# First-pair products on VectorE, x loads on two queues, and GpSimd work moved in an attention and expert kernel

### Which function is being tuned?

```python
h = conv(sign(x), sign(kernel), taps=3) + bias          # 248 tokens x 64
h = (h - moving_mean) * rsqrt(moving_var + eps) + beta
z = layernorm(h)
q, k, v = heads(z @ w_qkv.T + b_qkv)                    # 8 heads of 8
qgr, kgr = qr(q).Q, qr(k).Q                             # orthogonal columns, per head
dots = q @ k.T
a = concat([dots * scale, dots**2 * riem_scale, (qgr @ kgr.T)**2 * grassman_scale])
a = softmax(conv1x1(batchnorm(a)))                      # 24 maps -> 8 heads
h = h + proj(a @ v)
g = gelu-layer(layernorm(h) @ W1 + b1); probs = softmax(g @ Wg + bg)
h = h + probs[best] * (g @ Wd[best] + bd[best])         # the best of 8 experts
```

### What was edited?

The x of a pair is loaded with two neighbouring time steps to a row (1,024 bytes in place of 512), pairs 0 and 2 from SyncE's queue, 1 and 3 from ScalarE's; `ident` and the masks get a pack of their own, and the pack `weights` is issued last on ScalarE's queue. In the prologue VectorE makes the four products of the first pair's q and k straight from PSUM, between steps of its eliminations, from several PSUM banks. GpSimd's low part of `qs` waits for the end of the orthogonalization, and its three `fkl` subtractions for the pieces. The fills of `mbl`, `oc` and `vx` go to the first stage, and the expert bias is split in two fp32r parts (ScalarE, GpSimd) there instead of three bf16 parts in the prologue. Cut to its core:

```diff
 PACKS = {
-    "urgent": (("ident", 128), ("chan", 4 * C), ("kconv", TAPS * C)),
-    "weights": (("wqk", 4 * C), ("qk_bias", 4 * C), ("bmask", H), ("dmask", D), ("eye8", D * D)),
+    "masks": (("ident", 128), ("bmask", H), ("dmask", D), ("eye8", D * D)),
+    "urgent": (("chan", 4 * C), ("kconv", TAPS * C)),
+    "weights": (("wqk", 4 * C), ("qk_bias", 4 * C)),
...
+            def load_x(eng, p):
+                eng.dma_start(xt[:, p].rearrange("p (b t) c -> p b (t c)", b=2),
+                              x[2 * p:2 * p + 2].rearrange("b (p t) c -> p b (t c)", t=2)).then_inc(x_in[p], 16)
...
-                    for p in range(NP):
-                        sp.dma_start(xt[:, p], x[2 * p:2 * p + 2].rearrange("b (t p) c -> p (b t) c", p=XT)
-                                     ).then_inc(x_in[p], 16)
+                    for p in range(0, NP, 2):
+                        load_x(sp, p)
                     for pack in ("halved", "late"):
...
-                    for pack in ("urgent", "weights"):
+                    for pack in ("urgent", "masks"):
                         act.dma_start(packed[pack][:], packs[pack]).then_inc(loaded[pack], 16)
+                    for p in range(1, NP, 2):
+                        load_x(act, p)
+                    act.dma_start(packed["weights"][:], packs["weights"]).then_inc(loaded["weights"], 16)
...
+                            nc.scalar.copy(y_parts[:], cst["y_bias"][0:Y_LOW + 1]).then_inc(act_hi, 1)
...
+                            subtract(y_parts[at], cst["y_bias"][at], y_parts[at].bitcast(F32))
...
-                            pe.matmul(dst, ones3[:], y_parts[:, lo:hi], start=True, stop=False)
+                            pe.matmul(dst, ones2[:], y_parts[:, lo:hi], start=True, stop=False)
...
+        FIRST_BANKS = {T_Q2: 0, T_Q3: 1, T_K1: 3, T_K3: 0, T_G1: 3, T_G2: 0, T_G3: 1}
...
                     def prologue():
-                        link(gp.tensor_copy(y_parts[:], y_bias))
-                        link(gp.tensor_tensor(y_f[mid:], y_bias[mid:], y_parts[mid:], ALU.subtract))
-                        link(gp.tensor_copy(y_parts[mid:], y_f[mid:]))
-                        link(gp.tensor_tensor(y_f[bottom:], y_f[bottom:], y_parts[bottom:], ALU.subtract))
...
-                        product(2, fq[:, 0, 0, :], q2_raw, qa[:])
-                        product(3, fq[:, 0, 1, :], q3_raw, qa[:])
-                        pool.wait_ge(tile2_ready[T_Q1], 1)
-                        pool.wait_ge(pool_made, 2)
+                        pool.wait_ge(spread_ready, 2)
+                        pool.wait_ge(qs_high, 1)
                         gp.tensor_tensor(qs[C:], qa[C:], qs[C:].bitcast(F32), ALU.subtract).then_inc(qs_ready, 1)
                         pool.wait_ge(qs_ready, 1)
-                        product(5, kx[:, 1], k2_raw, ka)
-                        product(6, k3_made, k3_raw, ka)
-                        low_k(0, 2, kx[:, 0])
-                        low_k(1, 0, kx[:, 1])
-                        low_k(2, 1, k3_made)
+                        pool.wait_ge(piece_ready, 12)
+                        for n, ft in ((0, 2), (1, 0), (2, 1)):
+                            pool.wait_ge(kh_ready, n + 1)
+                            gp.tensor_tensor(fkl[:, 0, ft, :], kx[:, n], fkh[:, 0, ft, :].bitcast(F32), ALU.subtract
+                                             ).then_inc(kl_ready, 1)
...
+                        def first_product(k):
+                            n = PROLOGUE.index(k)
+                            dst, src, bias = {T_Q2: (fq[:, 0, 0, :], qa[:], 1), T_Q3: (fq[:, 0, 1, :], qa[:], 2),
+                                              T_K2: (kx[:, 1, :], ka, FT + 1), T_K3: (kx[:, 2, :], ka, FT + 2)}[k]
+                            dve.wait_ge(side_ready, n + 1)
+                            dve.wait_ge(side_free, n)
+                            nv.scalar_tensor_tensor(out=dst, in0=ps[:, side_bank(k, 0), 0:PW], scalar=fb[:, bias:bias + 1],
+                                                    in1=src, op0=ALU.add, op1=ALU.mult).then_inc(side_free, 1)
...
                         for d in range(D - 1):
                             n = D - 1 - d
+                            if d == 4:
+                                first_product(T_Q2)
+                            if d == 6:
+                                first_product(T_Q3)
...
                         for d in range(D):
                             n = D - 1 - d
+                            if d == 1:
+                                first_product(T_K2)
+                            if d == 4:
+                                first_product(T_K3)
```

More of the change, by code:

```diff
@@ L49 @@
 PART_END = PART_ROWS[-1] + 1
+Y_LOW = 64
 def audio_tower(nc, x, packs, out):
@@ L75, in hold @@
                 at += n
-        for pack in ("urgent", "weights", "late"):
+        for pack in ("masks", "late"):
             hold(pack)
@@ L95, in audio_tower @@
         wll = sb("wll", [128, 2, E + E * C], F32R)
-        y_parts = sb("y_parts", [PART_END, E + E * C], BF16)
-        ones3 = sb("ones3", [PART_END, NT], BF16)
+        y_parts = sb("y_parts", [Y_LOW + 1, E + E * C], F32R)
+        ones2 = sb("ones2", [Y_LOW + 1, NT], F32R)
+        mbl = sb("mbl", [128, 2, 6, C], F32R)
+        oc = sb("oc", [C + 1, PW])
+        vx = sb("vx", [NT, 2, 4, H, VW])
         zh = sb("zh", [128, NP, N], F32R)
@@ L131, in audio_tower @@
         with ExitStack() as st:
-            hold("halved", st)
+            for pack in ("urgent", "weights", "halved"):
+                hold(pack, st)
             aff = sb("aff", [NT, 2, C], stack=st)
+            ones3 = sb("ones3", [PART_END, NT], BF16, stack=st)
             kc = sb("kc", [CIN, TAPS * C], stack=st)
@@ L176, in audio_tower @@
             KQ_DONE, OFFSET_DONE, EARLY_DONE = 2, 5, 6
-            HI_WQK, HI_WF, HI_W1, HI_WALL = range(1, 5)
+            HI_WQK, HI_WF, HI_W1, HI_WALL, HI_Y = range(1, 6)
             POOL_ZEROS_DONE, POOL_OFFSET_DONE, POOL_WQK_DONE = 2, 7, 8
+            def load_x(eng, p):
+                eng.dma_start(xt[:, p].rearrange("p (b t) c -> p b (t c)", b=2),
+                              x[2 * p:2 * p + 2].rearrange("b (p t) c -> p b (t c)", t=2)).then_inc(x_in[p], 16)
             def pipeline(parts):
@@ L203, in _ @@
                 def _(pe):
-                    pe.wait_ge(loaded["urgent"], 16)
+                    pe.wait_ge(loaded["masks"], 16)
                     def turn_x(p):
@@ L329, in subtract @@
                         link(gp.tensor_tensor(dst, a, b, ALU.subtract))
+                    for n, (tile, value) in enumerate(((mbl[C:].bitcast(F32), 0.0), (oc[C:C + 1, :], 1.0),
+                                                       (vx[:, :, :, :, D:VW], 1.0), (ones2[:].bitcast(F32), 0.0),
+                                                       (ones2[0:1].bitcast(F32), 1.0), (ones2[Y_LOW:].bitcast(F32), 1.0))):
+                        gp.memset(tile, value).then_inc(pool_filled, 1)
+                        pool.wait_ge(pool_filled, n + 1)
                     link(gp.memset(wlo[C:, :].bitcast(F32), 0.0))
@@ L359, in low_weights @@
                             subtract(wll[:], wl, wlh[:].bitcast(F32))
+                        if p == 2:
+                            pool.wait_ge(act_hi, HI_Y)
+                            at = slice(Y_LOW, Y_LOW + 1)
+                            subtract(y_parts[at], cst["y_bias"][at], y_parts[at].bitcast(F32))
                     pipeline(((0, norm), (3, low_weights)))
@@ L395, in signs @@
                             assert early[0] == EARLY_DONE, early[0]
-                        nv.tensor_scalar(xs[:, p, :], ps[:, X_BANK + p, 0:2 * TIN], 0.0, 0.5, ALU.is_ge, ALU.subtract
-                                         ).then_inc(xs_ready, 1)
+                        nv.tensor_scalar(xs[:, p, :].rearrange("c (b n t) -> c b t n", b=2, t=2),
+                                         ps[:, X_BANK + p, 0:2 * TIN].rearrange("c (b t n) -> c b t n", b=2, t=2),
+                                         0.0, 0.5, ALU.is_ge, ALU.subtract).then_inc(xs_ready, 1)
                     def norms(p):
@@ L524, in audio_tower @@
             mbh = sb("mbh", [128, 2, 6, C], F32R, stack=st)
-            mbl = sb("mbl", [128, 2, 6, C], F32R, stack=st)
             fq = sb("fq", [128, 2, FT, PW], stack=st)
@@ L537, in audio_tower @@
             ebias = sb("ebias", [NT, 2, UH], stack=st)
-            vx = sb("vx", [NT, 2, 4, H, VW], stack=st)
             oT = sb("oT", [128, 2, 2, PW], stack=st)
@@ L541, in audio_tower @@
             otok = sb("otok", [NT, 4, C], stack=st)
-            oc = sb("oc", [C + 1, PW], stack=st)
             hn = sb("hn", [NT, 4, C], stack=st)
@@ L560, in audio_tower @@
                 sem("b_step"), sem("b_sqrt"), sem("spread_ready"), sem("m_ready"), sem("m_split"))
-            y_f = prob[0:PART_END].rearrange("p a o n -> p (a o n)")[:, 0:E + E * C]
-            y_split = sem("y_split")
```

(83 more changed lines are left out.)

### What does the profiler show before the change?

The page is one execution under the profiler, slowest core; times in us unless marked ns, Lnnn a source line. Parts: engine busy times, 40 slices in busy tenths (PEclk is TensorE's granted clock), DMA queues, the critical chain, the costliest instruction groups (busy, mean ns, idle before and its releaser), DMA issues.

```text
span 367.0 us, 6630 instructions; the slowest of 8 cores (362.3 to 367.0 us)
## 1 busy us (share of the span) xinstructions
PE 292.7 (80%) x2388; PEld 264.1 (72%) x2388; DVE 309.4 (84%) x611; ACT 213.2 (58%) x425; POOL 258.2 (70%) x350
## 2 busy tenths in 40 slices
PE   1897317376999699799799969988989799999980
PEld 0885106276988697697598769768869789779980
DVE  1678998999789999997989978798999986458883
ACT  2061522674675659577466848746577676867540
POOL 4375471589686879977878896787887774546893
PEclk9996555558899899899989969998999999999996
DMA  4632000000000000000000000000000000000002
GB/s 115 205 92 57 0 1 1 1 2 0 0 2 0 2 0 2 3 2 2 0 2 0 2 0 3 3 0 0 3 2 0 2 1 2 3 0 2 2 10 46
DMA packets 6932, 5.18 MB, mean 14 GB/s; under 512 B 4388, under 2 KB 6388, under 8 KB 6772
## 3 DMA queue, kind: packets, MB, share of 16 engines
q1 hardware_dynamic: 6612, 4.17, 4.2%
q10 hardware_dynamic: 288, 0.60, 0.6%
HBM read 3.24 MB, written 0.51 MB: 10 GB/s over the span
## 4 chain that ended last, share of the span: by engine, by line
DVE 36%; PE 19%; POOL 12%; issue 12%; ACT 11%; DVEq 0%; POOLq 0%
DVE fx L1371 10%; DVE Fh L1380 9%; PE ps L779 6%; POOL Fl L1150 6%; PE ps L705 5%; ACT fx L936 3%; DVE nmax L1468 3%; POOL nms L1165 3%; ACT prob L981 3%; PE ps L792 2%; POOL ebias L1170 2%; DVE Fl L1387 1%; ACT probT L990 1%; PE ps L738 1%; DVE tmp L1594 1%
## 5 line engine op out<-in xcount | busy, mean ns | idle before, releaser
L1150 POOL TENSOR_TENSOR Fl<-fx,Fh 128x496 fp32r<-128x496 f32 x80 | 108.6, 1360 | 28.8 <-DVE Fh L1380 23.8
L1371 DVE SCALAR_TENSOR_TENSOR fx<-fg,mix,fx 128x496 f32<-128x496 f32 x96 | 96.6, 1009 | 9.0 <-ACT fx L936 8.9
L779 PE MATMUL ps<-fkh,Fh 128*124 128x248 f32 x384 | 76.1, 309 | 10.3 <-DVE Fh L1380 6.7
L936 ACT ACTIVATE fx<-fq,mix 128x496 f32<-128x496 f32 x96 | 66.6, 715 | 27.8 <-POOL Fl L1150 14.7
L981 ACT ACTIVATE prob<-ps,ebias 124x248 f32<-124x248 f32 x128 | 52.6, 464 | 46.4 <-POOL ebias L1170 46.4
L779 PE MATMUL ps<-fkh,Fl 128*124 128x248 f32 x384 | 69.2, 291 | 3.7 <-POOL Fl L1150 2.5
L779 PE MATMUL ps<-fkl,Fh 128*124 128x248 f32 x384 | 68.4, 289 | 0.0
L779 PEld LDWEIGHTS ps<-fkh,Fh 128*124 128x124 f32 x384 | 57.8, 200 | 13.8 <-DVE Fh L1380 8.7
L1380 DVE CAST Fh<-fx 128x496 fp32r<-128x496 f32 x93 | 62.6, 674 | 0.0
L779 PEld LDWEIGHTS ps<-fkh,Fl 128*124 128x124 f32 x384 | 56.5, 197 | 5.4 <-POOL Fl L1150 5.4
L779 PEld LDWEIGHTS ps<-fkl,Fh 128*124 128x124 f32 x384 | 56.7, 198 | 0.0
(11 more groups left out here) (233 smaller groups left out, 527.3 us busy)
## 6 DMA issues: line engine op xcount, KB each, us to landing
halved<-in_halved SPq DMA_DIRECT2D x1, 1064.0 KB, 9.2
xt<-in_x SPq DMA_DIRECT2D x4, 250.0 KB
late<-in_late SPq DMA_DIRECT2D x1, 516.0 KB, 8.0
zs<-zh SPq DMA_DIRECT2D x8, 62.0 KB, 2.1
zs<-zl SPq DMA_DIRECT2D x8, 62.0 KB, 2.1
out_dram<-h_all SPq DMA_DIRECT2D x4, 124.0 KB
weights<-in_weights ACTq DMA_DIRECT2D x1, 296.0 KB, 7.1
urgent<-in_urgent ACTq DMA_DIRECT2D x1, 288.0 KB, 4.8
```

The source lines that it names most:

```text
L779: mm = pe.matmul(dst, F_[:, u % 2, o, ft, b * N + t * NT:b * N + (t + 1) * NT], k_[:, par, ft, b * N:(b + 1) * N], start=n == 0, stop=n == ...
L936: nc.scalar.activation(fx[:, k % 4], fq[:, (par + shift) % 2, ft, :], ACT.Copy, scale=mix[:, 0, ft, head:head + 1]).then_inc(part_ready, 1)
L1150: gp.tensor_tensor(Fl[:, u % 2, o, ft, :], fx[:, k % 4], Fh[:, u % 2, o, ft, :].bitcast(F32), ALU.subtract).then_inc(lo_ready[True], 1)
L1371: nv.scalar_tensor_tensor(out=fx[:, k % 4], in0=fg[:, (par + shift) % 2, ft, :], scalar=mix[:, 1, ft, head:head + 1], in1=fx[:, k % 4], op ...
```

### What were the times without the change?

| | |
|---|---|
| time, median of 3 runs | 368.4 us (367.33 to 369.09) |
| the profiled execution's own time (span, slowest core) | 367.0 us |
| spans of the 8 cores | 362.3 to 367.0 us |
| VectorE busy | 309.4 us (84%) |
| TensorE busy | 292.7 us (80%) |
| GpSimd busy | 258.2 us (70%) |
| ScalarE busy | 213.2 us (58%) |
| chain that ended last | VectorE 36%, TensorE 19%, GpSimd 12%, issue 12%, ScalarE 11% |

### What happened to the run time?

Slower: a run takes 0.83% more time than it did.

The changed kernel takes 371.53 us (371.03 to 371.95) against 368.39 us for the kernel before on the same chip: a ratio of 1.0083, with a 95% interval of 1.0062 to 1.0104. It is slower by 3.1 us. The forecast was 360.9 us, and 357.0 to 364.8 us as its range.

What follows compares the result with a forecast made beforehand. VectorE, held up by GpSimd, was taken to bound the stretch from 31.7 to 62 us. 368.4 - 4.2 (that stretch) - 3.3 (first stage, earlier x) = 360.9 us, range 357.0 to 364.8.

Steps and rivals of the forecast that it cites:

- half the rows and two queues bring x two to four microseconds earlier, 3.3 us less: First stage: TensorE waits for the second x until 10.41 us; x comes two to four microseconds earlier, 3.3 us less.
- nearly all of x's shift would reach the end of the stage: First stage: nearly all of the two to four microseconds on x reaches the stage's end, 3.3 us less.
- The forecast's own way to a slower kernel: VectorE's long steps not GpSimd's doing; products, later splits add 5.8 us; late weights cancel x's gain: 374 us; chance slower 0.03.
- The sum of the prologue: Prologue, VectorE's stretch from 31.7 to 62 us: 10 - 2.7 - 1.1 - 2.0 = 4.2 us less.
- GpSimd's work makes VectorE's steps long: Between 31 and 53 us: removing ten GpSimd operations that hold VectorE about 1 us each takes off 10 us.
- the products add their own time: Prologue: four products from PSUM added on VectorE, 0.68 us each, 2.7 us.
- the `qs` and `fkl` subtractions give part of it back: Later in the prologue: `qs` beside the mixing steps costs 1.1 us, `fkl` delaying VectorE's mixing costs 2.0 us.
- The bias matmul, forecast to cost the same: Expert bias matmul: in fp32r it should cost what its bf16 form did.

### Why was the prediction wrong?

The main cause, shown by taking it out and by putting it in alone: x arrives later, not earlier. With x alone loaded as before the changed kernel took 365.94 us instead of 371.53; with the new loads alone the kernel before took 373.92 us instead of 368.13. The step that failed is the one that read: half the rows and two queues bring x two to four microseconds earlier, 3.3 us less. In its place the second x came 6.7 us later (17.08 instead of 10.41 us) and the first stage, up to the barrier, ended 6.55 us later. That nearly all of x's shift would reach the end of the stage held, with the sign turned: with the new loads alone the second x came 6.4 us and the barrier 5.75 us later in the mean of the eight cores.

**The premise was not checked against the rate.** The DMA activity of the kernel before between 8 and 12 us, where x alone is under way (packets, MB, share of the 16 DMA engines):

```profile
DMA packets 856, 0.43 MB, mean 109 GB/s; under 512 B 8, under 2 KB 856, under 8 KB 856
...
q1 hardware_dynamic: 856, 0.43, 35.9%
```

The same stretch with rows of 1,024 bytes, two queues, and the weight packs held back until x had landed:

```profile
DMA packets 457, 0.46 MB, mean 114 GB/s; under 512 B 10, under 2 KB 457, under 8 KB 457
...
q10 hardware_dynamic: 368, 0.37, 27.5%
q1 hardware_dynamic: 89, 0.09, 6.4%
```

Half as many packets moved nearly the same bytes: 114 against 109 GB/s, with about a third of the DMA engines' time busy either way. (With the old x loads put back into the changed kernel the same stretch showed 99 GB/s.) So the longer rows and the second queue brought x 5 to 15% in speed, and a gain of two to four microseconds was not there to be had: in the mean of the eight cores TensorE used the second x at 9.74 us before, at 9.65 us with all x in one queue in the longer rows, and at 11.02 us with two queues and the packs held back. A megabyte of x needs some 9 us at this rate (1.0 MB / 0.11 MB per us, an estimate). The Trainium skill, page "DMA: Bandwidth & Descriptors", section "Why a DMA increments its semaphore by 16 and not by 1", says that a hardware-issued DMA uses the largest number of engines up to 16 that divides the slowest dimension on both of its sides. By it the 125 partitions of x give 5 of 16, 31%; the measured shares of 33.9 and 35.9% agree roughly, lying a little above it.

**What the old loads had done by their slowness was overlooked.** The sign of it stood in the profile: SyncE was occupied 8.94 us with issuing its four x loads, so the pack `halved` (1,064 KB) went out only at 9.73 us, behind x. The new rows are issued in 0.89 us for two loads, `halved` follows at 1.69 us and `late` at 2.24 us, while the second and fourth x go out from another queue at the same time. DMA activity of the changed kernel, 5 to 8 us (q1 is SyncE's queue, q10 ScalarE's):

```profile
DMA packets 336, 0.84 MB, mean 281 GB/s; under 512 B 10, under 2 KB 267, under 8 KB 267
...
q1 hardware_dynamic: 269, 0.79, 92.5%
q10 hardware_dynamic: 67, 0.06, 8.3%
```

and 12 to 16 us:

```profile
DMA packets 156, 0.52 MB, mean 130 GB/s; under 512 B 8, under 2 KB 82, under 8 KB 123
...
q1 hardware_dynamic: 77, 0.44, 26.6%
q10 hardware_dynamic: 79, 0.08, 5.8%
```

From 5 to 8 us 69 of the 336 packets have more than 8 KB: rows of `halved` (1,064 KB over 128 partitions are 8.3 KB each), some 0.59 MB of the 0.84. The other 200 on SyncE's queue are short, nearly all rows of the first and third x. ScalarE's queue, which has the second x, moved only 0.06 MB, in part still the masks. From 12 to 16 us the two queues' shares add up to 32%, about what x alone had, which suggests that both were on the engines that x goes to. In that stretch the weights move 0.44 MB in 77 packets (those of `halved`, and 4 KB rows of `late`) while ScalarE's queue moves 0.08 MB in 79 packets, nearly all of them 1 KB rows of x: nearly as many packets of each queue, but not of bytes. The Trainium skill, same page, section "Queues, rings and completion order", says that each engine takes turns between the queues it has work for, a packet at a time; a packet there is a bundle of several descriptors, where the packets of the profile are single rows. The equal counts, 77 and 79, agree with taking turns. That the packs are the cause, and not ScalarE's queue, is shown by two runs: with the packs held back until x had landed the second x came at 11.12 us, and with all x ahead of the packs in one queue at 9.97 us.

The forecast's own way to a slower kernel did not come about. It had VectorE's long steps not being GpSimd's doing, but with GpSimd's work moved a step on `tmp` of 1.14 us took 0.20. It also had the pack `weights` at the end of ScalarE's queue: ScalarE used it at 19.73 instead of 8.31 us, but the first matmul that needs it, at 26.25 us, waited for VectorE's `zl` and not for it.

**The first stage lost something besides x's delay.** The forecast gave the moved split of the expert bias no price there. With x loaded as before the first stage still ended at 30.39 instead of 29.54 us on the slowest cores, and in the mean of the eight cores 1.97 us later. About half of this, 1.05 us, came at VectorE's two `w1l` subtractions, which took 2.19 us in the mean instead of 1.14, beside GpSimd's subtraction for the bias (1.35 us). With the new loads but the old place of the split they took 1.48 us. The rest was there already: VectorE's last step on `qk` began 0.99 us later. Ahead of it lie a fourth x that TensorE used at 16.02 instead of 14.65 us, as the same x loads moved 99 GB/s here and 109 in the kernel before (8 to 12 us), and a new bias cast of 0.61 us on ScalarE. No run moved the split alone, so its price is read from the traces and not shown, and why the same loads ran slower stays open.

**The sum of the prologue held.** That GpSimd's work makes VectorE's steps long, that the products add their own time, and that the `qs` and `fkl` subtractions give part of it back was forecast as 4.2 us less; from the barrier to GpSimd's fifth subtraction of the mixing (`Fl`) it is 4.27 us less (45.69 to 41.42). With the old or the new loads alike, the new prologue took 41.4 to 41.5 us on every core, and the old one 45.7 on all but one (45.2). Term by term: the orthogonalization, from the copy of the Gram matrices to the end of its last product, went from 25.77 to 18.32 us with four products in it, so 10.4 us came off (25.77 - 18.32 + 4 x 0.73) where 10 was forecast; the products cost 0.73 us each, forecast 0.68; what the later `qs` and `fkl` subtractions gave back is 3.17 us together (from the end of that last product to the fifth `Fl`, 17.73 us became 20.90), forecast 3.1. No run takes these terms apart; they are read from the traces. The Trainium skill, page "SBUF — State Buffer", section "SBUF: two separate sides", calls the ports that VectorE and GpSimd share an exclusive lock, held for a whole instruction, where a VectorE instruction has two inputs in SBUF and the GpSimd instruction reads SBUF. The trace of the kernel before agrees: a step on `tmp` that took 0.19 us alone took 1.14 us and ended within 0.06 us of the GpSimd subtraction beside it. With the old loads this part is a gain that is measured: 365.94 us, a ratio of 0.9935 (0.9907 to 0.9963).

**The bias matmul, forecast to cost the same, probably cost a little more.** From the first of the expert layer to the end, 41.60 us became 41.92 us (in the mean of the eight cores 41.38 became 41.90, and with the new loads alone it was 41.45). The weight load of its fp32r form took 184 ns, that of its bf16 form 133 ns, 32 times. No run changed this matmul alone. The profiled spans add up: 6.55 - 4.27 + 0.20 (the slots between) + 0.32 = 2.8 us, from 367.0 to 369.8 us.

### What carries over to other kernels?

Before longer rows or a second queue are credited with speeding up a load, read the bytes per microsecond and the share of DMA engines in the stretch where that load runs alone, and try the new rows by themselves: here half the packets moved the same bytes only 5 to 15% faster. A slow issue can be what keeps a large, less urgent transfer behind an urgent one: when it gets faster, ask what starts next and on which engines, and keep the order by putting both in one queue or by a wait. When a change has parts at different stages, put a mark between them in the trace; here one part won 4.3 us and another lost 6.6, and only the sum was visible in the time. Look at such a mark on every core: the slowest one alone showed 0.85 us where the mean was 1.97.

### What did the runs show of the hardware?

Loads that went to 125 partitions ran at 99 to 114 GB/s with about a third of the DMA engines' time busy: 99 and 109 at rows of 512 bytes from one queue, 114 at rows of 1,024 bytes from two. Issuing four x loads occupied SyncE for 8.94 us with rows of 512 bytes and 4.73 us with rows of 1,024, but two of them in an otherwise empty queue only 0.89 us. Where two queues were under way together, 77 packets of one and 79 of the other in 4 us carried 0.44 and 0.08 MB: a load in short packets got little beside one in long packets.
